# Layer 1 of a perceiver: attention as one pipeline over eight tiles, its projections in three fp32r passes, and a routing map in two parts

### What does this kernel compute?

```python
# cross attention without a softmax over keys: scores times context, then a softmax over features
qkm = jnp.einsum('bqd,bkd->bqk', qm, km) * scale          # qm is layernorm(x), km = vm = context
out = jnp.einsum('bqk,bkd->bqd', qkm, vm)
...softmax(out, axis=-1)                                  # added to x
# self attention: two query heads of 128, one key and value head, rotary positions, causal
k = apply_rope(x @ Wk.T); v = x @ Wv.T
q = apply_rope(jnp.einsum('btd,hkd->bhtk', x, Wq))
scores = jnp.einsum('bhtk,bsk->bhts', q, k) * scale       # then mask and softmax
out = jnp.einsum('bhts,bsk->bhtk', w, v)
return out.transpose(0, 2, 1, 3).reshape(B, T, NKV * HS) @ Wo.T   # added to x
# mixture: softmax(layernorm(x) @ router), the top two experts of each row, gates normalized
```

### Which lines change?

Layer 1 is written as periods: in period j PE does the scores and `linear` of tile j, the projection, rotation transposes and head scores of tile j-1, sums and output of tile j-2, and the router's transposes and logits of tile j-3 (`ORDER` below is PE's order in a period, with the lag of each step). The loops are unrolled, all eight PSUM banks are shared out by step (`BANK`), and most tiles in SBUF exist once. DVE's order in a period is shown below; ACT's is: scores copy of tile j, high part of the second transpose of j-1, softmax copy of j-2, copies of the transposed scores of j, of the first transpose of j+1, of the router's rows of j-3, exponential of j, high part of the head outputs of j-2, copy of the rotated rows and both exponentials of the softmax of j-1. The projections take high and low parts of rows and weights, in three passes; ACT and POOL make the weights' parts at the start of the phase, ACT and DVE the rows'. Contexts have three buffers each, SP loads the whole of a tile's context at once, and no `Fori` is left in the phase. The router's logits are made per tile in the periods.

In the mixtures the map's product keeps the row numbers (24 columns) and the gates get sixteen matmuls of their own (`gates`) behind the first two products of the first tile. ACT makes the high parts of the first four pieces. `xh` is made straight from PSUM, ahead of `xf` at the start.

```diff
@@ -1266,20 +1210,21 @@
...
-        lane_hot = w2h[:, 0:4, :].rearrange("p a (b n) -> p (a b) n", n=P)
...
-        TOLD = 3 * ST + 1
-        told = w2l[:, 0:3, :].rearrange("p a d -> p (a d)")[:, 0:2 * T * TOLD].rearrange("p (i c) -> p i c", c=TOLD)
+        hot, values = (hh, hl) if n else (sb("hot", [P, 2 * T, P], F32R), sb("values", [P, 2 * T, P], F32R))
+        lane_hot = hot[:, 0:2 * T, :]
+        tile_hot = core.rows[:, 7, 0:2 * T * ST].rearrange("p (i m) -> p i m", m=ST)
+        row_told, gate_told = values[:, 0:2 * T, 0:ST + 1], values[:, 0:2 * T, ST + 1:3 * ST + 1]
@@ -1393,13 +1338,7 @@
...
-            dve.tensor_copy(gate_part[0][:], core.gate[:])
-            dve.tensor_scalar(told[:, :, 3 * ST:TOLD], core.gate[:].rearrange("p t k -> p (t k)").unsqueeze(2), 0.0, None, ALU.mult)
...
-            dve.tensor_tensor(gate_part[1][:], core.gate[:], gate_part[0][:].bitcast(F32), ALU.subtract)
+            dve.tensor_scalar(row_told[:, :, ST:ST + 1], tab("tile_id")[:, 0:2 * T].unsqueeze(2), 0.0, None, ALU.mult)
@@ -1432,11 +1371,7 @@
...
-            dve.tensor_tensor(told[:, :, 0:ST], tile_hot, row_part[:].unsqueeze(2).to_broadcast([P, 2 * T, ST]), ALU.mult)
-            for c, part in enumerate(gate_part):
-                dve.tensor_tensor(told[:, :, ST * (c + 1):ST * (c + 2)].rearrange("p (k t) m -> p k t m", k=2),
-                                  tile_hot.rearrange("p (k t) m -> p k t m", k=2),
-                                  part[:].bitcast(F32).rearrange("p t k -> p k t").unsqueeze(3).to_broadcast([P, 2, T, ST]), ALU.mult)
+            dve.tensor_tensor(row_told[:, :, 0:ST], tile_hot, row_part[:].unsqueeze(2).to_broadcast([P, 2 * T, ST]), ALU.mult)
@@ -1448,11 +1383,17 @@
...
+            dve.tensor_copy(gate_part[0][:], core.gate[:])
...
+            dve.tensor_tensor(gate_part[1][:], core.gate[:], gate_part[0][:].bitcast(F32), ALU.subtract)
...
-            dve.tensor_copy(core.gate_of[:], RP[:, 1, ST:2 * ST])
...
-            dve.tensor_tensor(core.gate_of[:], core.gate_of[:], RP[:, 1, 2 * ST:3 * ST], ALU.add).then_inc(gates_known, 1)
...
+            for c, part in enumerate(gate_part):
+                op = dve.tensor_tensor(gate_told[:, :, ST * c:ST * c + ST].rearrange("p (k t) m -> p k t m", k=2),
+                                       tile_hot.rearrange("p (k t) m -> p k t m", k=2),
+                                       part[:].bitcast(F32).rearrange("p t k -> p k t").unsqueeze(3).to_broadcast([P, 2, T, ST]), ALU.mult)
+            op.then_inc(gates_told, 1)
@@ -1474,10 +1415,17 @@
...
-                    dve.tensor_copy(high, stage[:, q % RING])
-                    dve.drain()
+                    if first and q < RING:
+                        dve.wait_ge(first_high, q + 1)
+                    else:
+                        dve.tensor_copy(high, stage[:, q % RING])
+                        dve.drain()
...
+            dve.wait_ge(gates_made, 1)
+            dve.tensor_copy(core.gate_of[:], RP[:, 1, 0:ST])
+            dve.drain()
+            dve.tensor_tensor(core.gate_of[:], core.gate_of[:], RP[:, 1, ST:2 * ST], ALU.add).then_inc(gates_known, 1)
@@ -1509,6 +1457,7 @@
...
+                pool.wait_ge(xf_made, m + 1)
@@ -1539,18 +1488,17 @@
...
+            def high_x(m):
+                act.wait_ge(xT_made, m + 1)
+                act.activation(xh[:].rearrange("p k n -> p (k n)"), XP[:, 0, :], ACT.Copy).then_inc(xh_made, 1)
...
+            def copy_x(m):
...
-                    x_T(m + 1)
+                    copy_x(m + 1)
@@ -1572,19 +1520,24 @@
...
+                    if isinstance(m, int) and m == 0:
+                        act.wait_ge(gates_known, 1)
...
+            for q in range(RING):
+                is_w1, c, k = piece(q)
+                act.wait_ge(piece_in[q], 16)
+                act.activation(w1h[:, k:k + 2, 512 * c:512 * c + 512], stage[:, q], ACT.Copy).then_inc(first_high, 1)
...
-            act.wait_ge(gates_known, 1)
-            x_T(0)
             high_x(0)
+            copy_x(0)
@@ -1595,11 +1548,11 @@
...
-            pe.matmul(RP[:, 1, 0:TOLD], tab("ident"), tab("spare"), start=True, stop=False)
+            pe.matmul(RP[:, 1, 0:ST + 1], tab("ident"), tab("spare"), start=True, stop=False)
...
-                op = pe.matmul(RP[:, 1, 0:TOLD], lane_hot[:, i, :], told[:, i, :], start=False, stop=(i == 2 * T - 1))
+                op = pe.matmul(RP[:, 1, 0:ST + 1], lane_hot[:, i, :], row_told[:, i, :], start=False, stop=(i == 2 * T - 1))
@@ -1633,7 +1586,15 @@
...
+            def gates():
+                pe.wait_ge(gates_told, 1)
+                for i in range(2 * T):
+                    op = pe.matmul(RP[:, 1, 0:2 * ST], lane_hot[:, i, :], gate_told[:, i, :], start=(i == 0), stop=(i == 2 * T - 1))
+                op.then_inc(gates_made, 1)
...
+                if isinstance(m, int) and m == 0 and c == 0:
+                    gates()
@@ -1697,83 +1658,99 @@
...
-        ctxn = sb("ctxn", [P, 2, NB, 2, D])
...
-        xn, xT = slots("xn", [P, D]), slots("xT", [P, K, P])
...
+        FAR_T, FAR_N = 3, 3
...
+        third = sb("ctxT2", [P, NB, K, SKP])
+        ctxT = [inputs.ctxT[:, 0], inputs.ctxT[:, 1], third[:]]
+        ctxn = [sb(f"ctxn{n}", [P, NB, 2, D]) for n in range(FAR_N)]
...
+        wqkvh, wqkvl, woh, wol = (sb(n, shape, F32R) for n, shape in (("wqkvh", [P, K, 4 * HS]), ("wqkvl", [P, K, 4 * HS]),
+                                                                     ("woh", [P, 2, D]), ("wol", [P, 2, D])))
...
+        BANK = {"LS": 0, "XT1": 1, "PTT": 2, "LT": 3, "XT0": 4, "QKV": 6, "ROWST": 5, "PV": 2, "LO": 7, "OT": 1,
+                "RT": 3, "LG": 5, "SC": 4, "WO": 6}
+        ORDER = (("LS", 0), ("XT1", 1), ("PTT", 2), ("LT", 0), ("XT0", -1), ("QKV", 1), ("ROWST", 3), ("PV", 2), ("LO", 0),
+                 ("OT", 2), ("RT", 1), ("LG", 3), ("SC", 1), ("WO", 2))
+        PERIODS = range(-1, T + 3)
...
+            load_ctxn(0)
+            load_ctxn(1)
+            load_ctxT(2)
+            load_ctxn(2)
+            for t in range(T - FAR_T):
+                wait_made(sp, "LS", t)
+                load_ctxT(t + FAR_T)
+                wait_made(sp, "LO", t)
+                load_ctxn(t + FAR_N)
...
+            for j in PERIODS:
+                if j == 0:
+                    for i, (low, raw, high) in enumerate(((wqkvl, wqkv, wqkvh), (wol, wo, woh))):
+                        pool.wait_ge(w_high, i + 1)
+                        pool.tensor_tensor(low[:], raw[:], high[:].bitcast(F32), ALU.subtract).then_inc(w_low, 1)
+                if is_tile(j - 3):
+                    rsqrt(2, j - 3)
+                if is_tile(j + 2):
+                    rsqrt(0, j + 2)
+                if is_tile(j):
+                    rsqrt(1, j)
...
+            def low_x(t):
+                dve.wait_ge(xh_ready, t + 1)
+                dve.tensor_tensor(flat(xl[:]), bank("XT1", t), flat(xh[:]).bitcast(F32), ALU.subtract).then_inc(free[place["XT1", t][0]], 1)
...
+            def last_score(t):
+                wait_read(dve, "LS", t)
...
+            def feature_softmax(t):
+                wait_made(dve, "LO", t)
+                dve.tensor_reduce(fm[:], bank("LO", t), X, ALU.max, negate=True).then_inc(fmax, 1)
...
+                variance(1, t)
...
+            def add_output(t):
+                wait_made(dve, "WO", t)
+                dve.tensor_tensor(x[:, t, :], x[:, t, :], bank("WO", t), ALU.add).then_inc(free[place["WO", t][0]], 1)
+                variance(2, t)
...
+            for j in PERIODS:
+                if is_tile(j - 3):
+                    add_output(j - 3)
+                if is_tile(j):
+                    last_score(j)
+                if is_tile(j - 1):
+                    low_x(j - 1)
+                if is_tile(j - 3):
+                    normed(2, j - 3, core.rows[:, j - 3, :])
+                if is_tile(j + 2):
+                    norm0(j + 2)
+                if is_tile(j - 1):
+                    rotate(j - 1)
+                if is_tile(j - 2):
+                    heads(j - 2)
+                if is_tile(j):
+                    feature_softmax(j)
+                if is_tile(j - 2):
+                    low_o(j - 2)
+                if is_tile(j - 3):
+                    logits(j - 3)
+                if is_tile(j - 1):
+                    softmax(j - 1)
+                if is_tile(j):
+                    normed(1, j, xn[1][:])
...
+                if j == -1:
+                    act.wait_ge(weights_in, WEIGHTS)
+                    act.activation(flat(wqkvh[:]), flat(wqkv[:]), ACT.Copy).then_inc(w_high, 1)
+                    act.activation(flat(woh[:]), flat(wo[:]), ACT.Copy).then_inc(w_high, 1)
...
+            def split_product(name, t, rows, weights, deep, low_from):
...
+                open_bank(name, t)
+                for k in range(deep):
+                    for e in (1, 0):
```

(5 more changed lines are left out.)

604 lines of the change are left out of this document (283 added, 321 removed).

### Where does the old version spend its time?

How to read it: one execution, slowest core, us unless ns; L and a number is a source line. 1 busy time by engine, 2 the same in 40 slices (tenths; PEclk the granted TensorE clock), 3 DMA queues, 4 the chain that set the end, 5 groups by cost and what they waited for, 6 DMA issues and landing times. The chain is left out here.

```text
span 1933.1 us, 39046 instructions
## 1 busy us (share of the span) xinstructions
PE 1757.6 (91%) x15004; PEld 1352.0 (70%) x15005; DVE 958.6 (50%) x1535; ACT 630.3 (33%) x1309; POOL 514.0 (27%) x398
## 2 busy tenths in 40 slices
PE   7999999999968999599999958586899999999996
PEld 5777777777746777478888723234788888888885
DVE  2444444444446766546467025456534783847800
ACT  2333333333322111155554412121333333333332
POOL 1111111111003100055555400001234443444432
PEclk9999999999978998599999958796899999999998
DMA  7311110111012000456668267233435663645612
GB/s 246 94 45 33 43 42 23 43 43 43 1 47 80 14 14 14 139 157 180 159 167 262 55 224 262 87 109 134 166 76 141 173 196 98 195 141 173 174 22 60
DMA packets 113768, 211.46 MB, mean 109 GB/s; under 512 B 8873, under 2 KB 29993, under 8 KB 113649
## 3 DMA queue, kind: packets, MB, share of 16 engines
q1 hardware_dynamic: 103376, 186.10, 29.3%
q0 software_dynamic: 10304, 24.12, 7.1%
HBM read 188.89 MB, written 23.40 MB: 110 GB/s over the span
## 5 line engine op out<-in xcount | busy, mean ns | idle before, releaser
L1526 POOL TENSOR_TENSOR x_hl<-rows,x_hh 128x512 fp32r<-128x512 f32 x138 | 191.7, 1389 | 262.3 <-ACT x_hh L1570 261.5
L1650 PE MATMUL x_YP<-x_w2l,x_hh 128*128 128x512 f32 x552 | 229.1, 415 | 6.3 <-DVE x_w2l L1479 5.7
L1628 PE MATMUL x_HP<-x_w1l,x_xh 128*128 128x512 f32 x552 | 221.5, 401 | 3.9 <-ACT x_xh L1549 3.9
L1477 DVE CAST x_w1h<-x_stage 128x1024 fp32r<-128x1024 f32 x96 | 107.7, 1122 | 229.1 <-PE x_HP L1633 226.5
L1651 PE MATMUL x_YP<-x_w2h,x_hh 128*128 128x512 f32 x552 | 217.9, 395 | 0.0
L1629 PE MATMUL x_HP<-x_w1h,x_xh 128*128 128x512 f32 x552 | 217.2, 393 | 0.0
L1555 ACT ACTIVATE rows<-x_HP 128x512 f32<-128x512 f32 x138 | 82.7, 599 | 370.7 <-PE x_HP L1633 370.6
L308 POOL TENSOR_TENSOR c_ctxl<-c_raw,c_ctxh 128x1024 fp32r<-128x1024 f32 x30 | 71.3, 2377 | 388.7 <-ACT c_ctxh L464 388.7
L1633 PE MATMUL x_HP<-x_w1h,x_xl 128*128 128x512 f32 x552 | 149.4, 393 | 0.0
L1654 PE MATMUL x_YP<-x_w2h,x_hl 128*128 128x512 f32 x552 | 149.1, 392 | 0.0
L486 ACT ACTIVATE c_sm<-c_sm,c_nmax 128x257 f32<-128x257 f32 x128 | 64.1, 503 | 209.4 <-DVE c_nmax L415 209.4
(11 more groups left out here) (315 smaller groups left out, 3253.5 us busy)
## 6 DMA issues: line engine op xcount, KB each, us to landing
x_stage<-in_w SPq DMA_DIRECT2D x192, 512.0 KB, 4.2
l_ctxT<-in_ctxT SPq DMA_DIRECT2D x32, 516.0 KB, 7.8
c_raw<-in_ctxT SPq DMA_DIRECT2D x32, 512.0 KB, 4.0
l_ctxn<-in_ctx SPq DMA_DIRECT2D x32, 512.0 KB, 6.5
c_maskt<-in_mask SPq DMA_DIRECT2D x8, 514.0 KB, 4.5
rows_out<-rows SPq DMA_DIRECT2D x16, 256.0 KB, 2.0
sums<-x SPq DMA_DIRECT2D x2, 2048.0 KB, 12.4
x<-in_x SPq DMA_DIRECT2D x1, 2048.0 KB, 13.7
```

Source lines behind the costliest of these rows:

```text
L1477: dve.tensor_copy(high, stage[:, q % RING])
L1526: pool.tensor_tensor(hl[:, 4 * c:4 * c + 4, :].rearrange("p k n -> p (k n)"), g[c % 2], hh[:, 4 * c:4 * c + 4, :].rearrange("p k n -> p (k ...
L1628: pe.matmul(HP[:, c % 2, :], xh[:, k, :], w1l[:, k, cols], start=(k == 0), stop=False)
L1650: pe.matmul(YP[:, 0, :], hh[:, k, :], w2l[:, k, :], start=(k == 0), stop=False)
```

### What were the times without the change?

| | |
|---|---|
| median of three runs | 1932.63 us (1932.52 to 1937.11) |
| the profiled execution | 1934.92 us, of which the span of the trace is 1933.1 us |
| PE, DVE, ACT, POOL busy | 91%, 50%, 33%, 27% of the span |
| mean granted clock of PE | 0.937 |
| layer 1 in the trace | from 1132.5 to 1329.1 us |
| head of mixture 0, head of mixture 1 | 795.6 to about 830, 1330.6 to about 1373 us |

### What did the forecast say?

In layer 1 no engine is full; PE waits for DVE's chains of small steps, then runs at 1.2 GHz. Layer 1 -36, mixture 1 -3.3, mixture 0 -0.6 sum to -40: median 1892.5 us, range 1876 to 1913.

### Faster or slower?

Faster: a run takes 2.4% less time than it did.

The changed kernel takes 1887.89 us (median; 1887.36 to 1889.49) where the kernel before, run beside it, took 1934.28 (1932.52 to 1937.11): ratio 0.976, 95% interval 0.9743 to 0.9777. The prediction was 1892.5 in a range of 1876 to 1913; as a drop, 40 was forecast and 46.4 measured. The profiled execution of the changed kernel took 1888.42.

The account below looks back on a forecast made before the run.

Parts of the forecast that it names:

- The terms for the fourth piece in mixture 1: Head of mixture 1: DVE earlier at the fourth weight piece by 0.95 - 1.0 + 3.0, given as -3.3 us.
- the -0.6: Head of mixture 0: 1.6 and 0.86 saved, 0.6 and 1.8 lost, less some rest; between -2 and +2 us.
- Fifteen hand-offs at 0.2: Rival, layer 1's cycle: hand-offs cost more than gaps of 0.07, period 18.5, kernel 1910 us; chance 0.15.
- The cycle: Layer 1, one period per tile: DVE's part 8.5, then PE's 7.7 at 2.4 GHz, together 16.2 us.
- The wait I named: Layer 1: PE's longest regular wait in a period would be in `scores_T`, for DVE's last column of the scores.
- The clock rival: Rival, layer 1: PE pauses about three times per period, half its parts run at 1.2 GHz, 1918 us; chance 0.08.
- a granted clock above 0.9: Sign for layer 1: granted clock above 0.9; the prediction would be wrong under 0.8.
- a cover that wasn't one: Start of layer 1: POOL's weight subtractions done by about 1148, before the first LO at 1149.7; uncovered up to 2 us.
- The tail: End of layer 1: the last tile goes through alone in 33 us, between 29 and 38.
- 0.7 a tile on the cycle: Layer 1: three passes save 8 us of PE in all, of which only 0.7 a tile on the cycle counts.
- Data: nothing: Layer 1: same bytes in some 160 us, DMA share 0.54, two periods between load and use, no cost.
- The warning sign that I set: Mixture 0: the prediction is wrong if the gate matmuls delay the second chunk.

Follow-up runs that it names:

- ls_first: Changed kernel with PE's scores of tile j+1 put ahead of the head scores of tile j-1: 1881.5 us, ratio 0.9740.
- wl_pieces: Changed kernel with POOL's two subtractions for the weights' low parts cut into pieces of 512 columns: 1881.7 us, ratio 0.9743.
- best1: Edits of ls_first_dve and wl_pieces, mixture 0's gate matmuls ahead of tile 1's transposes, POOL's output-weight subtraction in period 1, against the changed kernel: 1875.5 us.
- best2: best1 with PE's sums of a tile put ahead of the router's transposes of the tile before: 1872.8 us, ratio 0.9707.
- fp32: Changed kernel with layer 1's two projections as plain fp32 products, without high and low parts: 1888.5 us, ratio 0.9786.
- two_ctx: Changed kernel with two buffers instead of three for each kind of context: 1887.7 us, ratio 0.9766.
- mix_old: Changed kernel's layer 1 with both mixtures as they were before the change: 1893.5 us, ratio 0.9792.
- changed_again: Changed kernel, nothing altered, run again for comparison: 1884.3 us, ratio 0.9742.
- ls_first_dve: ls_first with ACT's scores copy ahead of the exponentials and DVE's last score ahead of adding the output: 1879.9 us, ratio 0.9730.

### Why was the prediction right, point by point?

**The mechanism held, the nearness of the sum is partly luck.** Layer 1 took 159.0 for the 160.7 of my terms, and that is a sum of errors: +0.6 to the first feature sums, -3.7 to the next two, -2.2 in five periods, +3.6 in the tail. Outside it mixture 0 came 1.9 worse than I said in the two traces, mixture 1 2.7 better, and 4.8 came ahead of all that was changed. Three sums don't come out as I wrote them. The terms for the fourth piece in mixture 1 make 2.95 and not 3.3. Those for mixture 0 make -0.1, and the -0.6 has only "some rest" behind the difference. Fifteen hand-offs at 0.2 make a period 2.6 longer, if they replace the six gaps, and not 2.3.

**The cycle: two terms had the wrong size, and a second chain is as long.** I had 8.5 for DVE (its terms make 8.6) and 7.7 for PE. At full clock the trace has 7.54 and 7.44, 15.0 together; `ls_first`, where PE does stand for the last score, shows that this chain closes, at 14.9. In the changed kernel itself PE's order with its stand (13.9 and 1.1) is 0.1 longer and sets the period. DVE's 1.0 is in the gaps: I added 0.07 behind operations, 0.42 in all. In the rows above `low_o` (0.41) starts 0.33 ahead of the logits' copy and that 0.07 ahead of the softmax: operations that don't wait for each other overlap, and following starts are nearer than the durations. The other way, I left the clock at 2.4 GHz; three of five periods paid 1.2 for a fall. So 78.8 for my 81 in five periods.

**The wait I named was in another place.** I expected PE's regular wait in `scores_T`. It is in the head scores, 1.10, the wait of "about 1.3" that I had put into DVE's shadow "unless DVE's part falls under some 7". DVE's part fell to 7.54 only, and the wait was out of the shadow all the same, by 0.1: PE needed the last score 7.68 behind the feature sums (1204.36 to 1212.04). `ls_first` shows how little hung on it: filled, the wait moves to `scores_T`, and the full-clock period stays (15.0 to 14.9). What it did cost was the clock behind it.

**The clock rival had the cause and not the size.** "PE pauses, and parts run at 1.2 GHz" happened, in some 3 us of three periods, 4 us in all, where that rival had 19 for five periods. I had wanted a granted clock above 0.9 for the layer: it is 0.85 for the whole, 0.94 in the periods, and low in the start and the tail. The Trainium skill ("TensorE: Matmul & The Clock Gate", section "A second HAM failure mode: psum-queue depth-cycling") has such falls where PE idles for moments between groups of matmuls while PSUM banks are cycled. The trace of the changed kernel agrees. `ls_first`, which cycles the same banks but fills the wait, stood at 1.00, and so did the other four kernels with the scores in that place; the eight without had 0.94 to 0.96 in the same five periods. Here the wait of 1.10 brings the fall, not the cycling by itself.

**The start: a cover that wasn't one.** I wrote that the weight subtractions are done before the first feature sums and cost nothing (without cover up to 2). They had no cover at all: they held DVE for 2.25, with PE behind it, and an inverse root behind the second of them. Cutting them up gave 3.0 us (`wl_pieces`); `best1` has 4.9, with its other orders. It didn't show in the total because I had priced the first feature sums at 17.2 behind the phase's start and they came at 17.8: I had taken `linear` at 1.2 GHz there (5.9; it took 5.7), but in `wl_pieces`, without the hold, it ran at full clock. To the feature sums of tile 1 I had 15.5 and of tile 2 14; 12.45 and 13.33 were measured.

**The tail** was 36.6 for 33, inside the 29 to 38. I had some 24 to the adding of the last output and 7.3 behind it, and 2 for the clock; the trace has 27.7 and 8.9, at a granted clock of 0.70. In `best2` the other order takes 1.3 off.

**The three passes.** "0.7 a tile on the cycle" is what the full-clock periods show, and 0.9 with the clock (`fp32`); what I left out is that the weights' parts cost 5 at the start. The net is 3, of a layer's gain of 37: the pipeline carries the change. "Data: nothing" holds, at a share of 1.04 for some 40 us too (`two_ctx`).

**Mixture 1: -3.3 was -5 to -6.** The part up to the first product with w1 was right: 1.6 from `mix_old` to `changed_again` (23.3 to 21.7), for 0.95 and 0.60. The high parts gave 2.2 at the first w2 product and 2.8 in the end, for 3.0. The term that is missing is the clock. The twelve products behind the stand of 5.72 begin at 1369.34 in the trace of before, and the next work of PE comes at 1374.30, 5.0 later:

```profile
1374.30 0.60 PE L1615 MATMUL x_XP<-table,rows 128*128 128x128 f32 x4
```

After the change it is 2.85 (1324.35 to 1327.20). I priced the stand as time that PE loses and not the slow matmuls behind it. They are worth 2.1 by these two traces and 1.4 by `mix_old`.

**Mixture 0: no effect that can be told.** Seven traces with the new mixture have 338.7 to 342.7 for the stretch, two with the old 339.5 and 340.6. My -0.6 can't be called right or wrong. The warning sign that I set, gate matmuls that delay the second chunk, is there: they stand in the open with 1.7. So is a cost that I didn't name, the clock behind the longer stand for the gather, some 2 us in three of eight traces with the gates in that place.

**4.8 us of the 46.5 I did not predict at all.** They lie ahead of mixture 0, in code that is the same. Thirteen traces of changed kernels end that stretch at 788.1 to 791.3, the one trace of before at 794.5. Part of it is chance: the last adding of cross attention 0 starts at 569.64 in before and 568.05 in the changed kernel, and in the thirteen anywhere from 567.0 to 569.7 (`ls_first_dve` and `best1` agree with before within 0.3, also in their clock of 0.97 in the first 100 us, where the changed kernel has 1.00). From there to the router's softmax the thirteen take 220.7 to 221.8, and before 224.9. Whether these 3.2 are the chance of its one traced execution or belong to the program stays open; without all 4.8 the sum of -40 stands against -41.7.

### What carries over to other kernels?

Price a software pipeline as a cycle: which engine's chain waits for which, and where it closes; then the place of the one visible wait matters less than what lies on the other side of it. Two chains can be equally long, so that taking a stand out of one gains nothing until the other is shortened too. A wait whose removal gains nothing by itself can still cost the clock behind it, so fill it with work that is ready anyway. And a long operation put on an idle engine is not free if it holds another engine meanwhile, or if small steps that others wait for queue behind it: cut it into pieces and place it.

### What did the runs show of the hardware?

POOL's subtractions of the weights held some of DVE's operations. Whole, one stretched a 128x32 DVE operation from 0.24 to 2.49, to its own end. Statistics of rows ran beside the next subtraction in their usual 0.69 (the row at 1140.52 above). In pieces of some 1.3 us they still hold DVE for part of a piece: in `best2`, where two pieces run from 1141.70, a normalization of 0.55 took 1.48 and a last score of 0.24 took 1.25.

```profile
1141.70 2.67 POOL L1773 TENSOR_TENSOR l_wol<-l_wo,l_woh 128x512 fp32r<-128x512 f32 x2
...
1141.77 1.48 DVE L1794 TENSOR_SCALAR l_xn<-x,l_mv,l_rstd 128x512 f32<-128x512 f32 x1 [0.66 <-POOL l_rstd L1765]
1143.17 1.25 DVE L1813 TENSOR_SCALAR l_lsl<-table,l_ls 128x32 f32<-128x32 f32 x1
```

The Trainium skill ("SBUF — State Buffer", section "SBUF: two separate sides") has the two engines share a port pair, which some kinds of DVE's instructions use and others don't, and which is held for the whole instruction by the one that comes first; both traces agree.

The first transfers of the layer show a DMA share of 1.04 and about 400 GB/s, and the landing of a transposed context rose from 7.8 to 11.3 us (median), without any wait on PE for it.
